# A linear-attention layer inside a twelve-layer kernel: one semaphore for two loads, the query turned earlier, a copy split over two engines and moved behind an exponential

## The chip, the cores and the metric

The kernel runs on one core of a Trainium2 chip. The metric is the device time of one execution in microseconds. The kernel is one program of twelve layers, run one after the other; the change touches only the tenth, `L3_xattn`.

## The reference

Twelve layers are added in turn to `x` of shape (8, 64, 256). The tenth is a linear attention of `x` (normalised) over a context `y` of shape (8, 1601, 256), with 16 heads of 16 channels, all in float32. Its mask-free core:

```python
def _L3_xattn_ref(x, y, Wq, bq, Wk, bk, Wv, bv, Wp, bp):
    q = softmax(_heads(x @ Wq.T + bq), axis=-1)
    k = softmax(_heads(y @ Wk.T + bk), axis=-1)
    v = _heads(y @ Wv.T + bv)
    k_cumsum = jnp.sum(k, axis=-2, keepdims=True)
    D_inv = 1.0 / jnp.sum(q * k_cumsum, axis=-1, keepdims=True)
    kv = jnp.einsum('bhnd,bhne->bhde', k, v)
    out = q + jnp.einsum('bhnd,bhde->bhne', q, kv) * D_inv
    return out.transpose(0, 2, 1, 3).reshape(B, T, C) @ Wp.T + bp
```

The softmax runs over the 16 channels of each head. `kv` needs the sum over all 1601 context rows of k times v.

## The kernel before

Each layer is a block with its own queue of instructions on every engine, ordered by semaphores, and closed by a barrier of all engines. The layer `l3_xattn` never projects the values of the context: it sums k (transposed) times the raw context with a column of ones, and multiplies this small sum with the value weights afterwards.

A batch has 1601 context rows: 13 tiles of 128 (the last of 65), in four groups of 4, 4, 4 and 1 tiles (`GROUPS`, `NG` = 4). With 8 batches there are `ALL` = 32 groups. Every engine runs the same loop over i = 0 to 37 (`ALL + LAG + 3`, with `LAG` = 3), in order of its own queue:

- TensorE (L2086): `keys(i)` projects group i from the feature-major context `cT` (L2041), then `sums(i - 3)` adds the group three back into banks 4 and 5 with the token-major context `ck` (L2055). One iteration after the last group of a batch has been summed, `turn_sums` transposes the copied sums (L2064); then `project_v` (L2074) and `attend` (L2083) follow, one per iteration. In iteration 2 the finished query is transposed (L2093).
- VectorE (L1953): adds the bias to the keys (L1918), takes the maximum per head (L1921), and for the group before sums the exponentials (L1927) and inverts the sums (L1928). The divided query (L1906 to L1908) follows group 0, the copy of the turned query (L1962) is in iteration 3. After a batch's sums it multiplies the block mask by the sum of keys (`k_by_ctx`, L1933), later `values` and `combine` (L1949 to L1951).
- GpSimd (L1980): subtracts the maximum of group i (L1984), then multiplies group i-1 by the inverse sums (L1989).
- ScalarE (L2000): in the iteration i = 4b+6 that ends a batch's sums, it first copies both halves of the sums from PSUM into `kg` (L2007), and then does the exponential of group i (L2010).
- SyncE (L1875): loads each batch into one of two slots. The feature-major load of batch b (L1880) waits until the keys of batch b-2 are projected; the token-major load (L532, and its last 65 rows, L533, in `load_ctx_tok`) waits until the sums of batch b-2 are complete (`ctx_summed`). Each kind of load and each slot has its own semaphore: `keys` waits for the first kind at a batch's first group, `sums` for the second. A batch's context is 1601 x 256 x 4 bytes, 1601 KB, in either layout.

Just ahead of the layer the weights of the next one (1024 KB) are put in the same DMA queue. TensorE waits for `kg_ready` before it starts the sums of the next batch, as these overwrite banks 4 and 5.

Of the kernel before, what the change touches and what calls it, by code (L numbers as in the profile page):

```python
# [8 lines left out]
B, S, D = 8, 64, 256  # L9
# [1775 lines left out]
def l3_xattn(L, nc, w, w_ready, at):  # L1785
# [8 lines left out]
    with ExitStack() as ctx:  # L1794
# [38 lines left out]
        q_ready = sem("q_ready")  # L1833
        q_turned = sem("q_turned")
        qT_ready = sem("qT_ready")
        feat_loaded = [sem("ctx_feat_loaded_%d" % n) for n in range(2)]
        tok_loaded = [sem("ctx_tok_loaded_%d" % n) for n in range(2)]
        one_ready = sem("one_ready")
        k_projected = sem("k_projected")
        k_taken = sem("k_taken")  # L1840
# [3 lines left out]
        k_summed = sem("k_summed")  # L1844
        k_ready = sem("k_ready")
        ctx_summed = sem("ctx_summed")
        kg_ready = sem("k_by_ctx_ready")
        G_turned = sem("G_turned")
        G_ready = sem("G_ready")
        kv_projected = sem("kv_projected")  # L1850
# [22 lines left out]
        with nc.Block() as block:  # L1873
            @block.sync
            def _(sp):  # L1875
                for b in range(B):
                    j = b % 2
                    if b >= 2:
                        sp.wait_ge(k_projected, NG * (b - 1))
                    sp.dma_start(cT[:, j, :, :], L.aps["ctx_feat"][b].rearrange("(k p) n -> p k n", p=P)  # L1880
                                 ).then_inc(feat_loaded[j], 16)
                    if b >= 2:
                        sp.wait_ge(ctx_summed, b - 1)
                    if b == 0:
                        sp.wait_ge(one_ready, 1)
                    load_ctx_tok(sp, ck[:, j, :, 0:D], L.aps["ctx_tok"][b], tok_loaded[j])

            @block.vector
            def _(dve):
# [38 lines left out]
                    nc.vector.reciprocal(per_head(gr, i), per_head(gr, i)).then_inc(k_summed, 1)  # L1928

                def k_by_ctx(b):  # L1930
                    dve.wait_ge(kg_ready, KT * b + KT)
                    for m in range(KT):
                        nc.vector.tensor_scalar(kcb[:, m, :], blk, kg[:, m, D:D + 1], None, ALU.mult  # L1933
                                                ).then_inc(kv_ready, 1)
# [18 lines left out]
                for i in range(ALL + LAG + 3):  # L1953
                    if i < ALL:
                        keys_taken(i)
                    if i == 0:
                        q_divided()
                    if 1 <= i <= ALL:
                        keys_summed(i - 1)
                    if i == 3:  # L1960
                        dve.wait_ge(q_turned, 1)
                        nc.vector.tensor_copy(qT[:, :, :], ps[:, 6:8, :]).then_inc(qT_ready, 1)  # L1962
                    done, g = divmod(i - LAG, NG)
                    if i >= LAG + NG - 1:
                        if g == NG - 1:
                            k_by_ctx(done)
                        if g == 1:
                            values(done - 1)
                        if g == 2:
                            combine(done - 1)  # L1970
# [21 lines left out]
            @block.scalar  # L1992
            def _(act):
                nc.scalar.preload_act_table_set("natural_log_exp_and_others")
                norm_scalar(L, act, ln_stats_ready, rstd_ready)
                act.wait_ge(zT_turned, 1)
                nc.scalar.activation(L.zT[:, 0, :], ps[:, 0, :], ACT.Copy).then_inc(zT_ready, 1)
                act.wait_ge(q_shifted, 1)
                nc.scalar.activation(q[:, :, :], q[:, :, :], ACT.Exp).then_inc(q_exp_ready, 1)
                for i in range(ALL + LAG + 3):  # L2000
                    done, g = divmod(i - LAG, NG)
                    if i >= LAG + NG - 1 and g == NG - 1:
                        act.wait_ge(ctx_summed, done + 1)
                        if done >= 1:
                            act.wait_ge(kv_ready, 3 * done)
                        for m in range(KT):
                            nc.scalar.activation(kg[:, m, :], ps[:, 4 + m, 0:D + 1], ACT.Copy).then_inc(kg_ready, 1)  # L2007
                    if i < ALL:
                        act.wait_ge(k_shifted, i + 1)
                        nc.scalar.activation(group_keys(i), group_keys(i), ACT.Exp).then_inc(k_exp_ready, 1)  # L2010
                    if i >= LAG + NG and g == 0:
                        act.wait_ge(G_turned, done)
                        nc.scalar.activation(GT[:, :, :], ps[:, 6, :].rearrange("p (a n) -> p a n", n=D), ACT.Copy
                                             ).then_inc(G_ready, 1)

            @block.tensor
            def _(pe):
# [12 lines left out]
                def keys(i):  # L2030
                    b, g = divmod(i, NG)
                    a, n, r = GROUPS[g]
                    if g == 0:
                        pe.wait_ge(feat_loaded[b % 2], 16 * (b // 2) + 16)
                    if i >= 2:
                        pe.wait_ge(k_taken, i - 1)
                    if i == 1:
                        pe.wait_ge(q_shifted, 1)
                    for u in range(n):
                        for k in range(KT):  # L2040
                            last = nc.tensor.matmul(group_psum(i)[:, u, :], cT[:, b % 2, k, (a + u) * P:(a + u) * P + r],  # L2041
                                                    wk[:, k, :], start=(k == 0), stop=(k == KT - 1))
                    last.then_inc(k_projected, 1)

                def sums(i):
                    b, g = divmod(i, NG)
                    a, n, r = GROUPS[g]
                    if g == 0 and b >= 1:
                        pe.wait_ge(kg_ready, KT * b)
                    if g == 0:  # L2050
                        pe.wait_ge(tok_loaded[b % 2], 32 * (b // 2) + 32)
                    pe.wait_ge(k_ready, i + 1)
                    for t in range(a, a + n):
                        for m in range(KT):
                            last = nc.tensor.matmul(ps[:, 4 + m, 0:D + 1], ks[0:r, b % 2, t, m * P:(m + 1) * P],  # L2055
                                                    ck[0:r, b % 2, t, :], start=(t == 0), stop=(t == CT - 1))
                    if g == NG - 1:
                        last.then_inc(ctx_summed, 1)

                def turn_sums(b):  # L2060
                    pe.wait_ge(kg_ready, KT * b + KT)
                    for f in range(KT):
                        for m in range(KT):
                            last = nc.tensor.transpose(ps[:, 6, f * D + m * P:f * D + (m + 1) * P],  # L2064
                                                       kg[:, m, f * P:(f + 1) * P], L.ident)
                    last.then_inc(G_turned, 1)
# [19 lines left out]
                for i in range(ALL + LAG + 3):  # L2086
                    if i < ALL:
                        keys(i)
                    if i == 2:
                        pe.wait_ge(q_ready, 1)  # L2090
                        for k in range(KT):
                            for t in range(NT):
# [1897 lines left out]
```

## Time and profile before

| What | us |
|---|---|
| Median of 3 runs | 3184.99 |
| All runs | 3181.54, 8406.69, 3184.99 |
| The profiled execution | 3181.54 |
| Its span, first to last instruction | 3179.8 |
| TensorE matmuls busy (88%) | 2795.1 |
| VectorE busy (52%) | 1643.3 |
| ScalarE busy (34%) | 1091.3 |
| GpSimd busy (16%) | 522.6 |
| Mean granted TensorE clock | 0.947 |

The layer `l3_xattn` lies between about 2774 and 3007 us of the span. Times below are microseconds from the span's start, a clock of 1.00 is 2.4 GHz and 0.50 is 1.2 GHz. A row of the timeline gives start, duration, engine, line, operation, what is written and read, and in brackets the idle time before it with what ended it. PE is TensorE, PEld its weight loads, DVE VectorE, ACT ScalarE, POOL GpSimd, SPq the queue of SyncE.

### The profile page before, as it was taken

How to read it: one execution, taken by the hardware profiler on the slowest of the kernel's cores; microseconds unless marked ns; L12 is line 12 of the kernel's file. 1: busy time of each engine (PE TensorE's matmuls, PEld its weight loads, DVE VectorE, ACT ScalarE, POOL GpSimd, SP SyncE). 2: the span in 40 equal slices, each digit the busy share in tenths (PEclk: the TensorE clock that was granted, in tenths of full speed). 3: DMA queues.
4: the chain of work that ended last, by engine and by line, in shares of the span. 5: the costliest groups of instructions: out<-in, count | busy, mean ns of one | idle time of the engine just before them, and what ended most of it. 6: DMA issues, size and time to landing. Idle time of an engine off the chain costs nothing. (4 is left out here: it accounts for less than half of the span.)

```text
span 3179.8 us, 43613 instructions
## 1 busy us (share of the span) xinstructions
PE 2795.1 (88%) x17456; PEld 1893.7 (60%) x17456; DVE 1643.3 (52%) x3618; ACT 1091.3 (34%) x1933; POOL 522.6 (16%) x280
## 2 busy tenths in 40 slices
PE   5899999999999998779999978998975689799876
PEld 2466666666666666545656535665962357688644
DVE  5556465655656443545555545763541250177563
ACT  2333333333333332225555436641321252211120
POOL 2112020202112000000000004761010041144200
PEclk8899999999999999889999989998987799899898
DMA  4123223131323211130100000115857338543001
GB/s 141 46 54 67 64 59 78 44 78 45 67 55 67 55 45 34 69 125 22 43 22 22 1 6 34 43 32 187 304 193 250 107 88 301 207 166 124 33 1 33
DMA packets 92096, 271.40 MB, mean 85 GB/s; under 512 B 7920, under 2 KB 57096, under 8 KB 85240
## 3 DMA queue, kind: packets, MB, share of 16 engines
q1 hardware_dynamic: 87896, 259.65, 26.9%
q0 software_dynamic: 2976, 8.13, 0.7%
q8 instruction: 138, 2.26, 0.3%
q10 hardware_dynamic: 1024, 0.86, 0.1%
q14 instruction: 62, 0.51, 0.1%
HBM read 256.64 MB, written 11.44 MB: 84 GB/s over the span
## 5 line engine op out<-in xcount | busy, mean ns | idle before, releaser
L1375 PE MATMUL L_xattn_bank<-L_xattn_keys_tok,L_xattn_probsT 119*128 119x257 f32 (+1 forms) x1792 | 451.5, 392 | 9.2 <-ACT L_xattn_probsT L1211 0.4
L1312 PE MATMUL L_xattn_wide<-L_xattn_keys_feat,weights_a 128*128 128x512 f32 (+2 forms) x1024 | 382.9, 517 | 1.3 <-DVE L_xattn_k_rnorm L1024 0.7
L1375 PEld LDWEIGHTS L_xattn_bank<-L_xattn_keys_tok,L_xattn_probsT 119*128 119x128 f32 (+1 forms) x1792 | 320.0, 190 | 96.1 <-issue 33.1
L1312 PEld LDWEIGHTS L_xattn_wide<-L_xattn_keys_feat,weights_a 128*128 128x128 f32 x1024 | 190.4, 191 | 151.8 <-issue 125.4
L1020 DVE COPY L_xattn_k_normed<-L_xattn_wide 128x833 f32<-128x833 f32 (+1 forms) x128 | 131.3, 1026 | 227.6 <-PE L_xattn_wide L1312 227.6
L2313 DVE TENSOR_TENSOR_SCAN L_attn_state<-L_attn_decay,L_attn_banks 128x1024 f32<-128x1024 f32 x80 | 182.7, 2286 | 69.6 <-PE L_attn_banks L2516 61.6
L1590 DVE CUSTOM_DVE_ANT_0 L_xattn_scores<-L_xattn_banks,L_xattn_mask 128x512 f32<-128x512 f32 (+1 forms) x256 | 131.5, 570 | 151.8 <-issue 151.8
L1126 POOL TENSOR_TENSOR L_xattn_keys_tok<-L_xattn_keys_tok,weights_a 119x1792 f32<-119x1792 f32 (+2 forms) x24 | 61.1, 2547 | 850.3 <-DVE L_xattn_keys_tok L965 850.3
L2419 POOL TENSOR_TENSOR L_attn_state<-L_attn_state,L_attn_C_rows 128x1024 f32<-128x1024 f32 x80 | 188.8, 2362 | 70.1 <-DVE L_attn_state L2313 70.1
L1205 ACT ACTIVATE L_xattn_scores<-L_xattn_scores,L_xattn_neg_max 128x833 f32<-128x833 f32 x128 | 119.6, 982 | 205.9 <-DVE L_xattn_neg_max L1045 205.9
L2516 PEld LDWEIGHTS L_attn_banks<-L_attn_B_diagonal,L_attn_dt_u_tok 128*128 128x128 f32 x1280 | 150.4, 193 | 66.3 <-issue 64.7
L1040 DVE CUSTOM_DVE_ANT_0 L_xattn_scores<-L_xattn_wide,L_xattn_mask_row 128x833 f32<-128x833 f32 x128 | 126.4, 1022 | 108.7 <-issue 108.7
L1656 ACT ACTIVATE L_xattn_probsT<-L_xattn_banks 128x512 f32<-128x512 f32 (+1 forms) x208 | 122.7, 597 | 163.6 <-PE L_xattn_banks L1728 163.6
L1211 ACT ACTIVATE L_xattn_probsT<-L_xattn_bank 119x512 f32<-119x512 f32 x128 | 76.4, 597 | 276.5 <-PE L_xattn_bank L1352 276.5
L3405 PE MATMUL L_ffn_banks<-L_ffn_slot_features,L_ffn_expert_w 128*128 128x128 f32 x1440 | 167.8, 277 | 3.0 <-DVE x_tok L3235 3.0
L2516 PE MATMUL L_attn_banks<-L_attn_B_diagonal,L_attn_dt_u_tok 128*128 128x128 f32 x1280 | 165.2, 283 | 3.9 <-ACT L_attn_B_diagonal L2375 3.9
L3405 PEld LDWEIGHTS L_ffn_banks<-L_ffn_slot_features,L_ffn_expert_w 128*128 128x128 f32 x1440 | 165.0, 193 | 3.8 <-DVE x_tok L3235 3.7
L1030 DVE TENSOR_TENSOR L_xattn_k_normed<-L_xattn_k_scale,L_xattn_k_normed 128x834 f32<-128x834 f32 x128 | 155.7, 1258 | 2.5 <-DMA L_xattn_k_scale<-L_xattn_k_scale_rows 2.5
L1728 PE MATMUL L_xattn_banks<-const,L_xattn_scores 128*128 128x128 f32 (+1 forms) x832 | 134.2, 288 | 24.7 <-DVE L_xattn_V L1581 10.7
L2406 POOL TENSOR_TENSOR L_attn_D_diagonal<-const,weights_a 128x256 f32<-128x256 f32 x2 | 1.2, 613 | 821.6 <-POOLq L3952 821.6
L1728 PEld LDWEIGHTS L_xattn_banks<-const,L_xattn_scores 128*128 128x128 f32 (+1 forms) x832 | 88.8, 142 | 79.3 <-issue 45.8
L1664 ACT ACTIVATE L_xattn_scores<-L_xattn_scores,L_xattn_neg_max 128x1601 f32<-128x1601 f32 x64 | 103.5, 1618 | 92.8 <-DVE L_xattn_neg_max L1593 92.8
(503 smaller groups left out, 4648.1 us busy)
## 6 DMA issues: line engine op xcount, KB each, us to landing
L_xattn_k_scale<-L_xattn_k_scale_rows SPq DMA_DIRECT2D x128, 417.0 KB, 5.0
L_xattn_ctx_feat<-in_ctx_feat SPq DMA_DIRECT2D x24, 1601.0 KB, 10.7
L_ffn_expert_w<-in_x_L_ffn SPq DMA_DIRECT2D x16, 2056.0 KB, 7.9
L_ffn_expert_w<-in_x_L_ffn SPq DMA_DIRECT2D x15, 1028.0 KB, 6.2
L_ffn_expert_w<-in_x_L_ffn SPq DMA_DIRECT2D x15, 1024.0 KB, 5.9
L_attn_C_rows<-L_attn_c_rows SPq DMA_DIRECT2D x48, 256.0 KB, 3.2
L_xattn_ctx_tok<-in_ctx_tok SPq DMA_DIRECT2D x8, 1536.0 KB
L_xattn_ctx_tok_and_one<-in_ctx_tok SPq DMA_DIRECT2D x8, 1536.0 KB
```

Source lines behind the costliest of these rows:

```text
L1020: nc.vector.tensor_copy(kn[:, s % 2, a:a + n], ps).then_inc(k_copied, 1)
L1030: nc.vector.tensor_tensor(k, spread[:, 2 * x:2 * x + 2, :], k, ALU.mult).then_inc(kn_ready, 1)
L1040: nc.vector.tensor_tensor_reduce(sc2[:, h, 0:HALF], ps, mrow[b % 2][:, :], 1.0, -3.0e38, ALU.add, ALU.max, mx[:, h:h + 1]).then_inc(s_take ...
L1312: last = nc.tensor.matmul(wide[:, 2 * h + c, 0:n], wk[:, k, p * P:(p + 1) * P], xnT[b % 2][:, k, a:a + n], start=(k == 0), stop=(k == KT - 1))
L1375: last = nc.tensor.matmul(bS[:, 0:D + 1], pT[0:r, c, a, :, :].rearrange("p h q -> p (h q)"), xn[b % 2][0:r, t, :], start=(i == 0), stop=(i ...
L1590: nc.vector.tensor_tensor_reduce(sc[:, j, a:a + n], ps[:, j, 0:n], mk[:, a:a + n], 1.0, -3.0e38, ALU.add, ALU.max, mx[:, j, c:c + 1]).then ...
L1656: nc.scalar.activation(pT[0:r, i % RING, :, :], ps[0:r, 6 + n % 2, :].rearrange("p (a n) -> p a n", n=P), ACT.Copy).then_inc(pT_ready, 1)
L1728: last = nc.tensor.transpose(ps[0:r, 6 + n % 2, j * P:(j + 1) * P], sc[:, j, t * P:t * P + r], L.ident)
L2313: nc.vector.tensor_tensor_scan(h[:, p % RING, :, :].rearrange("p m n -> p (m n)"), dA[:, p % RING, :, :].rearrange("p m n -> p (m n)"), ba ...
L2419: nc.gpsimd.tensor_tensor(state, state, C[:, g % C_RING, :].unsqueeze(1) .broadcast_to([P, 2, N]), ALU.mult).then_inc(hC_ready, 1)
L2516: last = nc.tensor.matmul(banks[:, i + j, t * P:(t + 1) * P], duT[d][:, t, m * P:(m + 1) * P], diag[:, g % DIAG_RING, t, :], start=True, s ...
L3405: last = nc.tensor.matmul(bank[:, c, :], w1[:, k, f:f + P], xT[:, j % 2, k, :], start=(k == 0), stop=(k == KT - 1))
```

## The change

Four edits, all in `l3_xattn`:

1. `keys` and `sums` no longer wait for separate semaphores: all loads of a slot count on one, and `keys` waits, at a batch's first group, for both the feature-major and the token-major load. `sums` waits for none.
2. The copy of the sums is split: ScalarE copies the first half, VectorE the second (ahead of its block products), each with its own semaphore; who waited for `kg_ready` waits for both.
3. On ScalarE the exponential of group i stands ahead of the copy in an iteration that has both.
4. TensorE transposes the query in iteration 0 instead of 2, and VectorE copies it in iteration 1 instead of 3.

```diff
--- before.py
+++ after.py
@@ -1833,8 +1833,7 @@
         q_ready = sem("q_ready")
         q_turned = sem("q_turned")
         qT_ready = sem("qT_ready")
-        feat_loaded = [sem("ctx_feat_loaded_%d" % n) for n in range(2)]
-        tok_loaded = [sem("ctx_tok_loaded_%d" % n) for n in range(2)]
+        loaded = [sem("ctx_loaded_0"), sem("ctx_loaded_1")]
         one_ready = sem("one_ready")
         k_projected = sem("k_projected")
         k_taken = sem("k_taken")
@@ -1844,7 +1843,8 @@
         k_summed = sem("k_summed")
         k_ready = sem("k_ready")
         ctx_summed = sem("ctx_summed")
-        kg_ready = sem("k_by_ctx_ready")
+        kg_act = sem("kg_act_ready")
+        kg_dve = sem("kg_dve_ready")
         G_turned = sem("G_turned")
         G_ready = sem("G_ready")
         kv_projected = sem("kv_projected")
@@ -1878,12 +1878,12 @@
                     if b >= 2:
                         sp.wait_ge(k_projected, NG * (b - 1))
                     sp.dma_start(cT[:, j, :, :], L.aps["ctx_feat"][b].rearrange("(k p) n -> p k n", p=P)
-                                 ).then_inc(feat_loaded[j], 16)
+                                 ).then_inc(loaded[j], 16)
                     if b >= 2:
                         sp.wait_ge(ctx_summed, b - 1)
                     if b == 0:
                         sp.wait_ge(one_ready, 1)
-                    load_ctx_tok(sp, ck[:, j, :, 0:D], L.aps["ctx_tok"][b], tok_loaded[j])
+                    load_ctx_tok(sp, ck[:, j, :, 0:D], L.aps["ctx_tok"][b], loaded[j])
 
             @block.vector
             def _(dve):
@@ -1928,7 +1928,10 @@
                     nc.vector.reciprocal(per_head(gr, i), per_head(gr, i)).then_inc(k_summed, 1)
 
                 def k_by_ctx(b):
-                    dve.wait_ge(kg_ready, KT * b + KT)
+                    dve.wait_ge(ctx_summed, b + 1)
+                    nc.vector.tensor_copy(kg[:, 1, :], ps[:, 5, 0:D + 1]).then_inc(kg_dve, 1)
+                    dve.wait_ge(kg_dve, b + 1)
+                    dve.wait_ge(kg_act, b + 1)
                     for m in range(KT):
                         nc.vector.tensor_scalar(kcb[:, m, :], blk, kg[:, m, D:D + 1], None, ALU.mult
                                                 ).then_inc(kv_ready, 1)
@@ -1957,7 +1960,7 @@
                         q_divided()
                     if 1 <= i <= ALL:
                         keys_summed(i - 1)
-                    if i == 3:
+                    if i == 1:
                         dve.wait_ge(q_turned, 1)
                         nc.vector.tensor_copy(qT[:, :, :], ps[:, 6:8, :]).then_inc(qT_ready, 1)
                     done, g = divmod(i - LAG, NG)
@@ -1998,16 +2001,15 @@
                 act.wait_ge(q_shifted, 1)
                 nc.scalar.activation(q[:, :, :], q[:, :, :], ACT.Exp).then_inc(q_exp_ready, 1)
                 for i in range(ALL + LAG + 3):
+                    if i < ALL:
+                        act.wait_ge(k_shifted, i + 1)
+                        nc.scalar.activation(group_keys(i), group_keys(i), ACT.Exp).then_inc(k_exp_ready, 1)
                     done, g = divmod(i - LAG, NG)
                     if i >= LAG + NG - 1 and g == NG - 1:
                         act.wait_ge(ctx_summed, done + 1)
                         if done >= 1:
                             act.wait_ge(kv_ready, 3 * done)
-                        for m in range(KT):
-                            nc.scalar.activation(kg[:, m, :], ps[:, 4 + m, 0:D + 1], ACT.Copy).then_inc(kg_ready, 1)
-                    if i < ALL:
-                        act.wait_ge(k_shifted, i + 1)
-                        nc.scalar.activation(group_keys(i), group_keys(i), ACT.Exp).then_inc(k_exp_ready, 1)
+                        nc.scalar.activation(kg[:, 0, :], ps[:, 4, 0:D + 1], ACT.Copy).then_inc(kg_act, 1)
                     if i >= LAG + NG and g == 0:
                         act.wait_ge(G_turned, done)
                         nc.scalar.activation(GT[:, :, :], ps[:, 6, :].rearrange("p (a n) -> p a n", n=D), ACT.Copy
@@ -2031,7 +2033,7 @@
                     b, g = divmod(i, NG)
                     a, n, r = GROUPS[g]
                     if g == 0:
-                        pe.wait_ge(feat_loaded[b % 2], 16 * (b // 2) + 16)
+                        pe.wait_ge(loaded[b % 2], 48 * (b // 2) + 48)
                     if i >= 2:
                         pe.wait_ge(k_taken, i - 1)
                     if i == 1:
@@ -2046,9 +2048,8 @@
                     b, g = divmod(i, NG)
                     a, n, r = GROUPS[g]
                     if g == 0 and b >= 1:
-                        pe.wait_ge(kg_ready, KT * b)
-                    if g == 0:
-                        pe.wait_ge(tok_loaded[b % 2], 32 * (b // 2) + 32)
+                        pe.wait_ge(kg_act, b)
+                        pe.wait_ge(kg_dve, b)
                     pe.wait_ge(k_ready, i + 1)
                     for t in range(a, a + n):
                         for m in range(KT):
@@ -2058,7 +2059,8 @@
                         last.then_inc(ctx_summed, 1)
 
                 def turn_sums(b):
-                    pe.wait_ge(kg_ready, KT * b + KT)
+                    pe.wait_ge(kg_act, b + 1)
+                    pe.wait_ge(kg_dve, b + 1)
                     for f in range(KT):
                         for m in range(KT):
                             last = nc.tensor.transpose(ps[:, 6, f * D + m * P:f * D + (m + 1) * P],
@@ -2086,7 +2088,7 @@
                 for i in range(ALL + LAG + 3):
                     if i < ALL:
                         keys(i)
-                    if i == 2:
+                    if i == 0:
                         pe.wait_ge(q_ready, 1)
                         for k in range(KT):
                             for t in range(NT):
```

## Rows read from the trace of the kernel before

**Rows 1.** A window: length, busy PE, PEld, DVE, ACT, POOL, clock, DMA, GB/s.

```profile
2850.00:2900.00 50.00, 50.00 (x251) 43.35 (x249) 38.49 (x50) 9.69 (x16) 25.44 (x16) 1.00 0.38 132
```

**Rows 2.** Waits: who waited for whom: us, times, longest.

```profile
PEld L_xattn_banks L2055 <- ACT L_xattn_k_by_ctx L2007: 2.4, 7, 0.3
```

**Rows 3.** Timeline, hand-over from one batch's sums to the next batch.

```profile
2870.05 3.67 PE L2041 MATMUL L_xattn_banks<-weights_b,L_xattn_ctx_feat 128*128 128x256 f32 x16
...
2873.76 1.23 DVE L1918 TENSOR_TENSOR L_xattn_k_tok<-L_xattn_banks,weights_b 128x1024 f32<-128x1024 f32 x1 [1.29 <-PE L_xattn_banks L2041]
...
2874.62 0.37 SPq L532 DMA_DIRECT2D L_xattn_ctx_tok_and_one<-in_ctx_tok  x1
...
2874.62 0.66 ACT L2007 ACTIVATE L_xattn_k_by_ctx<-L_xattn_banks 128x257 f32<-128x257 f32 x2 [3.10 <-PE L_xattn_banks L2055]
...
2875.01 1.22 DVE L1921 TENSOR_REDUCE L_xattn_group_max<-L_xattn_k_tok 128x64 f32<-128x1024 f32 x1
...
2875.03 0.77 SPq L533 DMA_DIRECT2D L_xattn_ctx_tok_and_one<-in_ctx_tok  x1
...
2875.34 3.74 PE L2055 MATMUL L_xattn_banks<-L_xattn_ctx_tok_and_one,L_xattn_k_tok 128*128 128x257 f32 x16
...
2875.84 0.37 SPq L1880 DMA_DIRECT2D L_xattn_ctx_feat<-in_ctx_feat  x1
...
2876.32 1.94 POOL L1984 TENSOR_TENSOR L_xattn_k_tok<-L_xattn_k_tok,L_xattn_group_max 128x1024 f32<-128x1024 f32 x1 [3.99 <-DVE L_xattn_group_max L1921]
...
2877.87 2.36 DVE L1933 TENSOR_SCALAR L_xattn_k_sum_block<-const,L_xattn_k_by_ctx 128x128 f32<-128x128 f32 x2
...
2878.28 1.06 ACT L2010 ACTIVATE L_xattn_k_tok<-L_xattn_k_tok 128x1024 f32<-128x1024 f32 x1 [3.00 <-POOL L_xattn_k_tok L1984]
...
2879.35 3.62 PE L2041 MATMUL L_xattn_banks<-weights_b,L_xattn_ctx_feat 128*128 128x256 f32 x16
```

**Rows 4.** One feature-major load: the issue at 2875.84, and its time to landing.

```profile
L1880 SPq DMA_DIRECT2D L_xattn_ctx_feat<-in_ctx_feat x1: 368/368/368, 2875.8 to 2875.8; - x1
...
DMA to landing us min/median/max: 11.0/11.0/11.0
```

**Rows 5.** Last token-major load: its tail's issue; a window at its end.

```profile
L533 SPq DMA_DIRECT2D L_xattn_ctx_tok_and_one<-in_ctx_tok x8: 765/765/7938, 2775.8 to 2949.7; - x8
...
2957.00:2957.50 0.50, 0.50 (x4) 0.42 (x4) 0.37 (x1) 0.29 (x1) 0.05 (x1) 1.00 0.04 12
```

**Rows 6.** Another layer: timeline and windows around a TensorE gap.

```profile
2496.55 8.08 PE L741 MATMUL L_xattn_banks<-L_xattn_ctx_tok,L_xattn_probsT 128*64 128x256 f32 x52 [4.37 <-DMA L_xattn_ctx_tok<-in_ctx_tok]
...
2500.00:2501.00 1.00, 1.00 (x8) 0.68 (x6) 0.00 (x0) 0.00 (x0) 0.00 (x0) 0.50 0.00 0
...
2502.00:2503.00 1.00, 1.00 (x14) 0.70 (x11) 0.00 (x0) 0.00 (x0) 0.00 (x0) 1.00 0.00 0
```

**Rows 7.** Timeline and a window of the layer's start.

```profile
2775.00:2787.00 12.00, 10.88 (x36) 7.30 (x37) 5.37 (x17) 2.19 (x4) 0.00 (x0) 0.75 1.02 365
...
2785.31 3.62 PE L2041 MATMUL L_xattn_banks<-weights_b,L_xattn_ctx_feat 128*128 128x256 f32 x16
...
2789.24 1.22 DVE L1918 TENSOR_TENSOR L_xattn_k_tok<-L_xattn_banks,weights_b 128x1024 f32<-128x1024 f32 x1
...
2793.46 1.35 DVE L1908 TENSOR_TENSOR L_xattn_q_tok<-L_xattn_q_tok,L_xattn_q_group 128x1024 f32<-128x1024 f32 x1
...
2796.39 1.04 PE L2093 MATMUL L_xattn_banks<-const,L_xattn_q_tok 128*128 128x128 f32 x8
...
2801.25 5.39 PE L2055 MATMUL L_xattn_banks<-L_xattn_ctx_tok_and_one,L_xattn_k_tok 128*128 128x257 f32 x16 [2.96 <-POOL L_xattn_k_tok L1989]
...
2806.48 3.62 PE L2041 MATMUL L_xattn_banks<-weights_b,L_xattn_ctx_feat 128*128 128x256 f32 x16
```

**Rows 8.** Timeline of the layer's end.

```profile
2979.74 3.74 PE L2055 MATMUL L_xattn_banks<-L_xattn_ctx_tok_and_one,L_xattn_k_tok 128*128 128x257 f32 x16 [0.68 <-POOL L_xattn_k_tok L1989]
...
2990.56 0.48 DVE L1933 TENSOR_SCALAR L_xattn_k_sum_block<-const,L_xattn_k_by_ctx 128x128 f32<-128x128 f32 x2
```

## Prediction

> **What bounds the kernel now.** I read the windows first: is the stage full, and of what? In its steady part TensorE is busy 50.00 of 50 us at full granted clock, VectorE 38.49, ScalarE 9.69 [rows 1]. So work taken off other engines buys nothing there, and each microsecond that TensorE newly waits is added to the end. Then the waits: the only regular wait of TensorE inside the loop is that of the sums' first weight load for ScalarE's copy of the last batch's sums, seven times, 2.4 us in all [rows 2]. That is all the change could gain. Then the timeline of one batch, to see what stands between the copy and its consumers [rows 3]; one batch stands for the seven hand-overs.
>
> **Edit 1, ScalarE's copy goes behind the exponential.** In iteration i=4b+6 ScalarE now does the exponential of group i and only then copies the first half of the sums of batch b; TensorE waits for that copy before it starts the next batch's sums. Follow the batch of [rows 3]:
> - The keys of that iteration end at 2873.7 (2870.05 + 3.67). VectorE adds the bias at 2873.76, takes the maximum from 2875.01, GpSimd subtracts from 2876.32 to 2878.26, ScalarE's exponential runs 2878.28 to 2879.34.
> - Before, the copies ran at 2874.62, and the sums started at 2875.34. Now the one copy left on ScalarE (0.33, half of the 0.66 of two) ends at 2879.34 + 0.33 = 2879.7, and the sums start at about 2879.75.
> - New wait: 2879.75 - 2875.34 = 4.4 us. Nothing fills it, as TensorE's queue is in order: behind the waiting sums stand the transposes of the sums and the next batch's keys.
> It can't be made up: the chain starts at the end of keys that TensorE itself has just computed, and VectorE, GpSimd and ScalarE are each idle before their step of it. It occurs in seven hand-overs (b=0 to 6; after the last batch no exponential is left): 7 x 4.4 = 30.8 us.
>
> **Edit 2, the second copy goes to VectorE.** It is queued where VectorE's block products began, at 2877.87 [rows 3]. The trace has no such copy on VectorE; bounds are ScalarE's 0.33 and VectorE's 1.22 for four times the elements [rows 3]. I take 0.4, so it is done at 2878.3, and at the upper bound at 2879.1, under ScalarE's 2879.7 either way: 0 us. VectorE's two block products then start at about 2879.7, not 2877.87; late next is its bias add for the following short group, by about 0.6 us, whose sums are three iterations away: 0. After the last batch the copy waits behind VectorE's combine until 2990.56 [rows 8], where ScalarE's two copies were over by then: up to +0.4. Against that, the 0.68 us wait for GpSimd in the last keys-free iteration [rows 8] vanishes behind the stall just before it. Together -0.3.
>
> **Edit 3, one semaphore for both loads.** Keys of batch b now wait for the token-major load too, which only the sums need. From b=2 on, that load is issued when the sums of batch b-2 end: 2874.62, its small tail 2875.03 [rows 3]. The keys of b started at 2879.35, 4.7 us later. How long does it take? No landing is shown for it. Lower bound: the last one, with nothing behind it, was issued at 2949.3, its tail at 2949.7, and its traffic ends at about 2957.5 [rows 5]: 8.2 us, so 2882.8 here. Upper bound: the feature load issued behind it at 2875.84 lands after 11.0 us, at 2886.8 [rows 4]. Alone this would cost 3.5 to 7.5 us a batch. But edit 1 moves the keys back: sums from 2879.75 for 3.9 us, then the transposes, gives 2883.8 at full clock, 2885.5 with the slow clock below. So the load is hidden behind the other stall at its lower bound, and sticks out by 1.3 to 3.0 us six times (8 to 18) at the upper. I take the lower bound, 0, as the token load is ahead of the feature load in the same queue.
> The Trainium skill (DMA: Bandwidth & Descriptors, "Queues, rings and completion order") says that each engine takes a queue's descriptors in ring order, though completion isn't first-in first-out per issuer. By that rule the sum is the same 0, and the case of the upper bound is the rival below; no run here shows the landing.
>
> **Edit 3 at the start.** The first keys (start 2785.31 [rows 7]) now wait for the first token load, third in the queue behind 1024 KB of weights and 1601 KB of features. From 2775 to 2787 the queue moved 365 GB/s x 12 us = 4.38 MB [rows 7]; the three make 4.33 MB, so the tokens land at about 2787.5 to 2788: keys of group 0 end at 2791.5 (full clock) to 2793.3 (half clock), not 2788.9. VectorE was busy with q until 2789.24 anyway [rows 7], so 2.3 to 4.1 us count.
>
> **Edit 4, q is turned in iteration 0.** TensorE now waits after the first keys until q is divided. VectorE gets there only after it has taken and maximised group 0 (2.5 us) and has summed, inverted and multiplied q (3.1): before, this multiply started at 2793.46 and took 1.35, to 2794.8 [rows 7]. With edit 3 it is 2797.1 to 2798.8. Then 8 transposes (2.0 us at half clock, 1.04 at full), group 1's keys 3.6, so they end at 2802 to 2804.3, where before TensorE had computed two groups by 2796.4. From there the chain to the first ready keys is 6.3 us: bias add and maximum 2.5, sum and reciprocal of group 0 on VectorE beside GpSimd's subtraction (1.93), then GpSimd's multiply (1.94). First sums: 2808.5 to 2810.7, against 2801.25 [rows 7]. They took 5.39 us there at half clock; I let them off a part of that, so keys of batch 1 start 6 to 9 later than 2806.48. Moving VectorE's copy of the turned q (1.16 us) two iterations forward falls in this slack. Lower bound without edit 3's part: 4. I take 8.5.
>
> **The clock.** TensorE has been at 2.4 GHz through the steady part; what do 4.4 us of idling do? Nearest row: 4.37 us of waiting for a load at 2496.55, after which the granted clock was 0.50 until about 2501, and 1.00 from 2502 [rows 6]. Low over 4.5 busy us, that cost 2.2. The gap of 2.96 us before the first sums was followed by 16 matmuls in 5.39 us, where others take 3.74 [rows 3, 7]: 1.65. Lower bound: part of the low stretch falls in the idle time, 0.8. I take 1.7 each: 7 x 1.7 = 11.9, with 5.6 and 15.8 as ends.
>
> **Sum**, against the profiled execution (3181.54, span 3179.8; the median of the runs shown is 3184.99, 3.4 above, one run of three lies far off): 30.8 + 0 - 0.3 + 0 + 8.5 + 11.9 = +50.9, so 3232.4. Half of the 3.4 goes on top: 3234. That is 1.5% slower.
>
> **Rivals.**
> - The load is late as well (upper bound of edit 3): +8 to +18, up to 3252. For it: feature load right behind, 11.0 us. Against: order of issue, and the 8.2 us. The point from which it decides is a landing later than 2885.5. Chance 0.13.
> - The clock holds, or comes back inside the idle time: 11.9 becomes about 3, and the start loses less: 3222. Against it both rows of gaps. Chance 0.08.
> - Longer low stretches, with two of the known length per stall (3.4 each): +12, 3246. Chance 0.05.
> - Other side, not slower: the exponential isn't what ScalarE's copy waits for, because GpSimd's subtraction runs early enough. It decides from a subtraction that ends before 2873.9 (2875.34 less the exponential's 1.06 and the copy's 0.33); in [rows 3] it ends at 2878.26, and its input at 2876.23. Then the split copy saves up to 7 x 0.34 = 2.4 and only the start costs: 3182 to 3192. Chance 0.03.
> - Main case, 3234 with 3222 to 3246 as its own range: 0.71.
>
> **Range and chances.** 3213 (30.8 + start 4 - 0.3, clock near 0 at the lower end) to 3256 (load at its upper bound with the slow clock) holds more than 8 in 10. Two per cent, about what a measurement of this kernel tells from no change, is 63.7 us, or 3248.7: half of the late-load case (0.06), a part of the longer low stretches (0.02) and the tail of the main case (0.03) lie above: slower 0.11. Faster by 2% would need more idle TensorE time than the whole stage has: 0.01. Same 0.88.
>
> **What would show it.** In the changed profile's waits: the sums' weight load waits for ScalarE's copy seven times at about 4.4 us (step of edit 1); keys of batches 2 to 7 wait for nothing, or up to 3 us for a load (edit 3); the q transposes follow a gap of 5 to 6 us (edit 4); the granted clock shows 0.5 stretches in each batch. Batch period 24.9 + 4.4 + 1.7 = 31 us. I am wrong if the sums don't wait, if keys wait for more than 3 us, or if the clock stays at 1.0.

## The result and the profile after

The changed kernel takes 3239.35 us, median of four runs (3234.41 to 3240.38), against 3183.26 of the kernel before (3180.61 to 8406.69, four runs). The ratio is 1.0176, with a 95% interval of 1.0156 to 1.0196: slower by 1.8%, inside the two per cent that the prediction had set as its bound. 3234 was forecast. Nothing on record explains the one run of 8406.69 us; the median does not hang on it.

| In the profile | Before | After |
|---|---|---|
| The profiled execution, us | 3181.54 | 3242.19 |
| Span, us | 3179.8 | 3240.4 |
| Layer, from its first matmul to its addition to `x` | 2774.93 to 3004.25: 229.3 | 2783.07 to 3064.79: 281.7 |
| TensorE matmuls busy, us | 2795.1 | 2822.7 |
| Mean granted clock | 0.947 | 0.938 |

The layer is 52.4 us longer, and what follows it is as long as before (175.6 us from that addition to the end of the span in both). The other 8.1 us of the profiles' difference lie ahead of the layer, in code that is the same. They are scatter: over the thirteen profiles of this study the layer's first matmul starts between 2773.6 and 2786.3 us. So in what follows the length of the layer in a profile carries the small comparisons, and the ratio of the timed runs stands beside it. It is one execution each, and holds 2 or 3 us of luck of its own: the clock falls at somewhat different places from profile to profile, in the layer's last microseconds too.

The waits of the changed kernel in the layer (who waited for whom: us in total, times, longest), to be held against [rows 2]:

```profile
PEld L_xattn_banks L2056 <- ACT L_xattn_k_by_ctx L2012: 32.6, 7, 4.7
PE L_xattn_banks L2056 <- ACT L_xattn_k_by_ctx L2012: 29.5, 7, 4.2
...
PE L_xattn_banks L2095 <- DVE L_xattn_q_tok L1908: 5.7, 1, 5.7
...
PE L_xattn_banks L2043 <- DMA L_xattn_ctx_tok_and_one<-in_ctx_tok: 4.0, 1, 4.0
...
PE L_xattn_banks L2056 <- POOL L_xattn_k_tok L1992: 2.2, 1, 2.2
```

Four waits, and the first carries the result: the sums (now L2056) wait seven times for ScalarE's copy (L2012), 4.2 us each. The keys wait once for the token-major load, at the start, and never again. The timeline of one hand-over, which answers to [rows 3], and the issue of the next batch's load:

```profile
2905.33 1.03 PE L2043 MATMUL L_xattn_banks<-weights_b,L_xattn_ctx_feat 128*65 128x256 f32 x4
2905.53 0.37 SPq L532 DMA_DIRECT2D L_xattn_ctx_tok_and_one<-in_ctx_tok  x1
...
2907.22 1.93 POOL L1987 TENSOR_TENSOR L_xattn_k_tok<-L_xattn_k_tok,L_xattn_group_max 128x1024 f32<-128x1024 f32 x1 [3.98 <-DVE L_xattn_group_max L1921]
...
2908.77 0.36 DVE L1932 COPY L_xattn_k_by_ctx<-L_xattn_banks 128x257 f32<-128x257 f32 x1
...
2909.19 1.06 ACT L2006 ACTIVATE L_xattn_k_tok<-L_xattn_k_tok 128x1024 f32<-128x1024 f32 x1 [6.75 <-POOL L_xattn_k_tok L1987]
2910.15 0.37 ACT L2012 ACTIVATE L_xattn_k_by_ctx<-L_xattn_banks 128x257 f32<-128x257 f32 x1
...
2910.57 5.23 PE L2056 MATMUL L_xattn_banks<-L_xattn_ctx_tok_and_one,L_xattn_k_tok 128*128 128x257 f32 x16 [4.21 <-ACT L_xattn_k_by_ctx L2012]
...
2916.08 3.62 PE L2043 MATMUL L_xattn_banks<-weights_b,L_xattn_ctx_feat 128*128 128x256 f32 x16
...
2936.23 0.37 SPq L532 DMA_DIRECT2D L_xattn_ctx_tok_and_one<-in_ctx_tok  x1
```

GpSimd's subtraction, ScalarE's exponential and then the copy stand one behind the other, and the sums start as the copy ends. VectorE's copy was over 1.4 us earlier. The period, the time from one batch to the next, is 2936.23 - 2905.53 = 30.70 us from load to load, where it was 24.89. The 5.81 us more are 4.2 us of idle time and 1.6 us by which the 16 matmuls behind it are slow (5.23 against 3.63 elsewhere). The windows over them (length, busy us of each engine, granted clock, DMA share, GB/s) show 1.2 GHz for most of the first, and 2.4 GHz again in the second:

```profile
2910.60:2913.90 3.30, 3.30 (x8) 2.67 (x9) 3.12 (x6) 0.42 (x1) 1.07 (x3) 0.54 1.09 400
2914.10:2917.00 2.90, 2.90 (x17) 2.53 (x16) 0.00 (x0) 0.60 (x1) 1.73 (x1) 1.00 0.63 249
```

The start, against [rows 7]:

```profile
2796.88 5.41 PE L2043 MATMUL L_xattn_banks<-weights_b,L_xattn_ctx_feat 128*128 128x256 f32 x16 [4.04 <-DMA L_xattn_ctx_tok_and_one<-in_ctx_tok]
...
2807.95 1.97 PE L2095 MATMUL L_xattn_banks<-const,L_xattn_q_tok 128*128 128x128 f32 x8 [5.67 <-DVE L_xattn_q_tok L1908]
...
2820.56 5.42 PE L2056 MATMUL L_xattn_banks<-L_xattn_ctx_tok_and_one,L_xattn_k_tok 128*128 128x257 f32 x16 [2.16 <-POOL L_xattn_k_tok L1992]
...
2825.82 3.62 PE L2043 MATMUL L_xattn_banks<-weights_b,L_xattn_ctx_feat 128*128 128x256 f32 x16
```

From the layer's first matmul (2783.07) to the keys of batch 1 it is 42.75 us, before 2806.48 - 2774.93 = 31.55: 11.2 us more. With seven periods of 5.81 (40.7) and about 0.5 in the tail that makes the 52.4.

### The profile page after: what moved, and what is told of

The parts are those of the page before. It is cut to its first block and busy times, and to the rows that moved or that the text cites. A ratio compares the mean times of both kernels' runs of the same rounds, so it can differ in the third digit from the quotient of the medians.

```text
span 3240.4 us, 43628 instructions
## 1 busy us (share of the span) xinstructions
PE 2822.7 (87%) x17456; PEld 1910.0 (59%) x17456; DVE 1634.3 (50%) x3626; ACT 1088.7 (34%) x1925; POOL 522.3 (16%) x280
## 5 line engine op out<-in xcount | busy, mean ns | idle before, releaser
L2056 PE MATMUL L_xattn_banks<-L_xattn_ctx_tok_and_one,L_xattn_k_tok 128*128 128x257 f32 (+1 forms) x416 | 108.5, 416 | 31.6 <-ACT L_xattn_k_by_ctx L2012 29.5
```

## The experiments

All but the changed kernel, whose times are those of the result, were timed in three rounds beside the kernel before, whose median was 3185 to 3186 us in these. "Layer" is the length defined above.

| Kernel | Layer, us | Against before | Median, us | Ratio (95%) |
|---|---|---|---|---|
| before | 229.3 | | 3185.4 | |
| changed | 281.7 | +52.4 | 3239.4 | 1.0176 (1.0156 to 1.0196) |
| only the order on ScalarE | 275.7 | +46.4 | 3229.0 | 1.0135 (1.0113 to 1.0157) |
| only the split copy | 268.7 | +39.4 | 3223.2 | 1.0120 (1.0103 to 1.0137) |
| only the shared semaphore | 263.9 | +34.6 | 3222.1 | 1.0110 (1.0087 to 1.0133) |
| only the early query | 233.7 | +4.4 | 3188.6 | 1.0015 (1.0001 to 1.0028) |
| changed, order undone | 274.3 | +45.0 | 3232.7 | 1.0143 (1.0120 to 1.0166) |
| changed, semaphore undone | 279.9 | +50.6 | 3235.2 | 1.0153 (1.0132 to 1.0174) |
| changed, query undone | 276.7 | +47.4 | 3232.0 | 1.0137 (1.0113 to 1.0161) |
| changed, order and semaphore undone | 270.6 | +41.3 | 3225.0 | 1.0123 (1.0099 to 1.0148) |
| changed, gap filled | 274.3 | +45.0 | 3230.5 | 1.0129 (1.0107 to 1.0151) |
| changed, order undone, gap filled | 263.4 | +34.1 | 3217.8 | 1.0104 (1.0087 to 1.0121) |
| before, start's gap filled | 226.3 | -3.0 | 3182.8 | 0.9992 (0.9981 to 1.0002) |

**Each part alone on the kernel before.** The order, with both copies left on ScalarE:

```diff
+                    if i < ALL:
+                        act.wait_ge(k_shifted, i + 1)
+                        nc.scalar.activation(group_keys(i), ..., ACT.Exp).then_inc(k_exp_ready, 1)
                     done, g = divmod(i - LAG, NG)
                     if i >= LAG + NG - 1 and g == NG - 1:
                         ...
-                    if i < ALL:
-                        ...
```

> The kernel before with ScalarE's exponential put ahead of the copies of the sums, and nothing else; both copies stay on ScalarE. Theory: the sums wait for exponential plus two copies, about 4.2 + 0.3 us, seven times, plus 1.6 us of slow clock each: 7 x 6.1 = 43 more than the kernel before, 3226. Rival (the order only bites together with the shared semaphore or the split): under 10 more.

Measured +46.4 in the layer and +44 in the medians, where 43 was expected; its waits name ScalarE's copy, at 31.4 us in seven:

```profile
PE L_xattn_banks L2055 <- ACT L_xattn_k_by_ctx L2010: 31.4, 7, 4.5
```

The order is enough by itself for nearly the whole loss, so the theory stands and the rival falls. The slow clock was not the same each time, though: behind seven equal gaps of 4.48 us the 16 matmuls took between 5.22 and 6.79 us.

The shared semaphore:

```diff
-        feat_loaded = ...
-        tok_loaded = ...
+        loaded = [sem("ctx_loaded_0"), sem("ctx_loaded_1")]
...
-                        pe.wait_ge(feat_loaded[b % 2], 16 * (b // 2) + 16)
+                        pe.wait_ge(loaded[b % 2], 48 * (b // 2) + 48)
...
-                        pe.wait_ge(tok_loaded[b % 2], 32 * (b // 2) + 32)
```

> The kernel before with one semaphore for both loads of a slot, and nothing else. Theory: with nothing else to hide it, the keys of batches 2 to 7 wait for the token-major load, 3.5 us or more each, and a slow-clock stretch of up to 1.6 us follows where the idle time is long enough; the first keys wait 4 us, of which 2 to 4 count: 3 + 6 x (3.5 to 5.1) = 24 to 34 more, 3207 to 3217. Rival (the load lands in 4.7 us): 3 us more, 3186. Rival (it lands only with the feature-major load behind it, after 12 us): 6 x 9 = 54 more.

Here the load's wait comes into the open. Its waits, and one batch of its timeline (issue of the load, then the keys that wait for it):

```profile
PEld L_xattn_banks L2040 <- DMA L_xattn_ctx_tok_and_one<-in_ctx_tok: 24.7, 7, 3.9
PE L_xattn_banks L2040 <- DMA L_xattn_ctx_tok_and_one<-in_ctx_tok: 22.8, 7, 3.7
```

```profile
2898.24 0.37 SPq L532 DMA_DIRECT2D L_xattn_ctx_tok_and_one<-in_ctx_tok  x1
...
2906.79 5.41 PE L2040 MATMUL L_xattn_banks<-weights_b,L_xattn_ctx_feat 128*128 128x256 f32 x16 [3.66 <-DMA L_xattn_ctx_tok_and_one<-in_ctx_tok]
```

The keys that wait for the load start 8.6 us after its issue (7.3 to 8.6 over the six batches), and the keys behind the gap are slow again in all but one of the seven. +34.6 in the layer and +37 in the medians are a little over the upper end of the 24 to 34 expected. The rival by which the load lands only with the one queued behind it, after 12 us, falls. The Trainium skill's rule (DMA: Bandwidth & Descriptors, "Queues, rings and completion order") that an engine takes a queue's descriptors in ring order agrees with these 7.3 to 8.6 us.

The early query alone:

```diff
-                    if i == 2:
+                    if i == 0:
                         pe.wait_ge(q_ready, 1)
...
-                    if i == 3:
+                    if i == 1:
                         dve.wait_ge(q_turned, 1)
```

> The kernel before with the query transposed in iteration 0 and copied in iteration 1, and nothing else. Theory: TensorE idles about 5.9 us before the transposes, and the slow clock follows: first sums 4 to 6 us later, 3188. Rival: hidden in the gap of 3 us that TensorE had before its first sums anyway, under 2 us.

+4.4 in the layer, with a wait of 5.9 us for the divided query. The total is as expected, but partly by luck: the first sums come 6.3 us later (32.65 us after the layer's first matmul instead of 26.32), a little more than the 4 to 6, and the end of the layer gives 2.0 back, where the granted clock was 0.86 over the last 12 us, against 0.58 in the kernel before. The medians differ by 3.4, and their interval (0.3 to 9 us) does not rule the rival out by itself; the later first sums do.

The split copy alone:

```diff
-                        for m in range(KT):
-                            nc.scalar.activation(kg[:, m, :], ps[:, 4 + m, 0:D + 1], ACT.Copy).then_inc(kg_ready, 1)
+                        nc.scalar.activation(kg[:, 0, :], ps[:, 4, 0:D + 1], ACT.Copy).then_inc(kg_act, 1)
...
+                    dve.wait_ge(ctx_summed, b + 1)
+                    nc.vector.tensor_copy(kg[:, 1, :], ps[:, 5, 0:D + 1]).then_inc(kg_dve, 1)
```

> The kernel before with the copy of the sums split over ScalarE and VectorE, and nothing else. From the run that kept the split copy and the early query (layer 270.6 us long, against 233.7 with the early query alone): the sums wait 2.9 us for VectorE's copy, seven times, and the slow clock adds up to 3.3 us each: 3183 + 37 = 3220, layer 266. Rival (that run's loss belongs to the pair of early query and split copy): 3185.

+39.4 in the layer and +38 in the medians, against 37 expected; the rival falls. The copy itself takes 0.36 us, but stands in VectorE's queue behind the maximum, the sum and the reciprocal of its iteration. Its timeline, with that reciprocal:

```profile
2961.18 0.55 DVE L1929 RECIPROCAL L_xattn_group_rsum<-L_xattn_group_rsum 128x64 f32<-128x64 f32 x1
2961.65 0.36 DVE L1933 COPY L_xattn_k_by_ctx<-L_xattn_banks 128x257 f32<-128x257 f32 x1
...
2962.11 6.58 PE L2059 MATMUL L_xattn_banks<-L_xattn_ctx_tok_and_one,L_xattn_k_tok 128*128 128x257 f32 x16 [2.88 <-issue]
```

"Issue" means that the profile names no releaser, but the matmuls start 0.1 us after VectorE's copy ends, and ScalarE's half was over at 2958.80, 3.3 us before. The seven waits make 20.1 us, so about half of the 39 is idle time and the rest the slow clock behind it.

**Parts taken back from the changed kernel.** First the order (the two pieces on ScalarE changed back, copy first, still one copy on each engine):

> The changed kernel with edit 3 of the change taken back alone (ScalarE copies its half of the sums before the exponential again); shared semaphore, split copy and early query stay. Theory (two waits overlap in the changed kernel, and only the longer counts): the 7 waits of 4.2 us and their slow-clock stretches (1.6 us each, batch period 30.7 against 24.9) go, 7 x 5.8 = 41 less, but the keys of batches 2 to 7 then come up 4.7 us after the token-major load was issued and wait for its landing, 3.5 us or more, six times, with a slow clock after it: 6 x 5.1 = 31 back, so about 3229. Rival (the parts simply add, the load is early enough anyway): 3239 - 41 = 3198, and keys wait for no load after the first batch.

Both were wrong: 3232.7. Taking the order back gives only 7.4 us of the layer. The keys wait for no load after the first batch (so the theory's second half fails), yet the 41 us aren't won (so the rival fails too). What takes the place of ScalarE's wait is VectorE's copy, 2.9 us seven times, which I had not put into this expectation. In its timeline the matmuls behind that shorter gap are slower, in the last four of the seven hand-overs, than those behind the longer one:

```profile
2964.42 6.55 PE L2056 MATMUL L_xattn_banks<-L_xattn_ctx_tok_and_one,L_xattn_k_tok 128*128 128x257 f32 x16 [2.88 <-issue]
```

The period settles at 30.7 us as before. The first three hand-overs were cheaper, behind the same gap:

```profile
2846.85 5.39 PE L2056 MATMUL L_xattn_banks<-L_xattn_ctx_tok_and_one,L_xattn_k_tok 128*128 128x257 f32 x16 [2.88 <-issue]
...
2876.38 3.71 PE L2056 MATMUL L_xattn_banks<-L_xattn_ctx_tok_and_one,L_xattn_k_tok 128*128 128x257 f32 x16 [2.88 <-issue]
```

So in one kernel the same 2.88 us of idle time cost nothing more (3.71), 1.7 us more (5.39) and 2.8 us more (6.55). The same with separate semaphores as well:

> The changed kernel with the order on ScalarE and the separate semaphores both taken back: what is left is the split copy and the early query. Theory: early query 4 to 6 us more than the kernel before; the split copy now waits for VectorE, which is free only after the maximum and the sum of its group, later than ScalarE's two copies were (2877.9 against 2875.3 in the trace of before): the sums wait about 2.9 us instead of 0.3, seven times, 18 to 20 more, and up to 7 x 1.6 if the clock falls. So 3183 + 5 + 19 to 30 = 3207 to 3218. Rival (the split copy costs nothing, as the prediction has it): 3188.

The waits are as expected (20.1 us in seven), the layer 270.6, so +36.9 over the early query alone, more than the 19 to 30, and the median of 3225 lies above the 3207 to 3218. The rival falls. The period is 30.8 at the end; 2.9 of wait less the 0.3 of before leave 3.3 us a batch to the slow clock.

The semaphore alone:

> The changed kernel with separate semaphores for the two loads again; all else stays. Theory: the load is hidden behind the copy's wait in every batch but the first, so only the first keys come earlier, by 4 us of idle time and a part of a slow-clock stretch: VectorE is busy with the query till then anyway, so 3 to 6 us less, 3233 to 3236, and the batch period stays 30.7. Rival (the load's wait is inside the 4.2 us as well, or delays each batch): the period falls, 20 us less or more.

1.8 us of the layer: the keys of batch 1 come 5.0 us earlier (37.76 after the first matmul instead of 42.75), but two of its first periods (from sums to sums) are 32.3 and 31.5 instead of 30.7, before they settle at 30.9, because the slow clock lasts longer behind the same gap:

```profile
2834.74 6.78 PE L2059 MATMUL L_xattn_banks<-L_xattn_ctx_tok_and_one,L_xattn_k_tok 128*128 128x257 f32 x16 [4.21 <-ACT L_xattn_k_by_ctx L2013]
```

In no batch does TensorE wait for a load, and the copy's wait is 29.5 us in seven here too. So the load was hidden behind the copy's wait in every batch but the first.

The query alone:

> The changed kernel with the query transposed in iteration 2 and copied in iteration 3 again; all else stays. Theory: the idle gap of 5.7 us before the transposes goes, and with it a slow-clock stretch; the first sums come 6 to 7 us earlier: 3232 to 3234. Rival (the start is bound by VectorE's chain over the query whatever TensorE does): less than 2 us, 3238.

5.0 us less in the layer and 7 in the medians. The first sums come 5.2 us earlier, a little short of the theory's 6 to 7; the rival of less than 2 us falls.

**Is the slow clock the rest?** Unneeded matmuls into a free bank fill the gap.

```diff
                     if g == 0 and b >= 1:
+                        keep_busy(L, ps[:, 6, :], 6)
                         pe.wait_ge(kg_act, b)
```

> The changed kernel, with six unneeded matmuls (128x512, into bank 6, which is free then) ahead of TensorE's wait for the copied sums, 7 times. They take 3.6 us and lie inside the 4.2 us in which TensorE idles. Theory (the idle gap lets the clock fall, which costs 1.6 us a batch): the granted clock stays at 1.00 through the batches and the period falls from 30.7 to 29.1, so 7 x 1.6 = 11 less, 3228. Rival (the 16 matmuls after the gap are slow for another reason, the queue or the semaphores): no change, 3239.

The timeline (each of the six shows as two records), and a window over the first sums:

```profile
2901.09 5.31 PE L204 MATMUL L_xattn_banks<-const 128*128 128x512 f32 x12
...
2906.24 3.63 PE L2057 MATMUL L_xattn_banks<-L_xattn_ctx_tok_and_one,L_xattn_k_tok 128*128 128x257 f32 x16
```

```profile
2905.60:2908.90 3.30, 3.30 (x15) 2.52 (x14) 3.04 (x6) 0.42 (x1) 1.07 (x3) 1.00 1.08 401
```

The clock stays at 1.00, and the sums' matmuls take 3.63 us right behind. I had sized the filler wrongly: six took 5.3 us, not 3.6, and so 0.8 us more than the copy needed. The period is 29.88, not the 29.1 expected: 1.6 us of clock gained, 0.8 given back. The layer is 7.4 us shorter; 5.7 of that are the seven hand-overs, the rest the clock at its start and end. The rival, that the matmuls are slow for another reason than the clock, falls.

With the order undone the gap is 2.9 us, and three such matmuls fit it:

```diff
                     if g == 0 and b >= 1:
+                        keep_busy(L, ps[:, 6, :], 3)
                         pe.wait_ge(kg_act, b)
```

> The changed kernel with ScalarE's copy ahead of the exponential again, and three unneeded matmuls (128x512, bank 6) ahead of the wait for the copied sums, seven times. They take 2.6 of the 2.9 us in which TensorE idles. Theory (a wait of 2.9 us costs 5.8 us a batch because two slow-clock stretches follow it): the clock stays at 1.00; the keys then start 7.6 us after the token-major load's issue, 0.9 us before it lands (8.5 us in the run with the shared semaphore alone), so TensorE waits 0.9 us for the load in each batch from the third on. Period 24.9 + 2.6 + 0.9 = 28.4 to 28.7, against 30.7: 3218, and the load's wait is seen. Rival (the period is set by something else at 30.7): no change, 3232.

```profile
2897.29 0.37 SPq L532 DMA_DIRECT2D L_xattn_ctx_tok_and_one<-in_ctx_tok  x1
...
2897.96 2.74 PE L204 MATMUL L_xattn_banks<-const 128*128 128x512 f32 x6
...
2901.00 3.71 PE L2057 MATMUL L_xattn_banks<-L_xattn_ctx_tok_and_one,L_xattn_k_tok 128*128 128x257 f32 x16 [0.30 <-issue]
...
2904.98 3.62 PE L2043 MATMUL L_xattn_banks<-weights_b,L_xattn_ctx_feat 128*128 128x256 f32 x16
```

Period 27.85, layer 263.4 against 274.3: against the settled 30.7, 2.9 us a batch come back though the sums start 3.7 us after the load's issue in both, so the rival falls, and in that kernel the slow clock costs as much as the wait. The load's wait that I expected does not appear: the keys start 7.7 us after its issue (2904.98 - 2897.29) and wait for nothing. So the load was done within 7.7 us here. The median of 3217.8 meets the 3218 expected, but the sum behind that number held a wait of 0.9 us a batch that did not come.

The same trick on the kernel before:

```diff
+                    if i == LAG:
+                        keep_busy(L, ps[:, 4, :], 3)
```

> The kernel before with three unneeded matmuls (128x512, bank 4, which the sums overwrite) ahead of the first sums, where TensorE idles 3.0 us, and nothing else. Theory: the clock stays at 1.00, the first 16 matmuls of the sums take 3.7 instead of 5.4 us, and the layer is 1.7 us shorter: 227.6 against 229.3, and 3181.5, which three rounds cannot tell from 3183. Rival: the stretch falls a few us later instead, no gain.

```profile
2808.44 3.71 PE L2055 MATMUL L_xattn_banks<-L_xattn_ctx_tok_and_one,L_xattn_k_tok 128*128 128x257 f32 x16 [0.39 <-POOL L_xattn_k_tok L1989]
```

The first sums take 3.71 us instead of the 5.39 of [rows 7]: the 1.7 us expected. The layer is 3.0 shorter; 0.9 of that lies ahead of the filler and isn't its doing. The timed runs cannot tell it from the kernel before (0.9981 to 1.0002). It is the only version that comes out at or below it.

## Why the prediction was right, and where its sizes were off

The numbers of the edits are those of the prediction: its edit 1 is the third of the list of changes, its edit 3 the first.

- Edit 1 (order on ScalarE): 4.4 us seven times forecast, 4.2 measured, by the forecast chain. Right, and shown by the order alone.
- Edit 2 (copy on VectorE): 0 forecast under ScalarE's cover, with 0.4 for the copy; 0.36 measured, and it ends 1.4 us ahead of ScalarE's. But the prediction only said that the cover holds, not what the edit costs without it. Alone it is 39 us of the layer, nearly as much as edit 1, as its place in VectorE's queue is 2.9 us late, and the slow clock behind that wait costs about as much again.
- Edit 3 (shared semaphore): in the batches 0, by the lower bound of 8.2 us for the load; 0 measured, as the keys come up 10.5 us after the load's issue. But 8.2 was no lower bound: by the traces' records of semaphore updates, the load's last increment comes 7.1 to 7.7 us after its issue in the changed kernel, and 8.2 to 9.0 in the kernel before (batches 2 to 7 of each). With the cover gone the edit costs 35 us.
- Edit 3 at the start and edit 4: 8.5 forecast, 11.2 measured. This is the term that was mis-sized. The first token load landed 13.8 us after the layer's first matmul, where the sum over the traffic gave 12.6 to 13.1 (2787.5 to 2788, less 2774.93). The 16 matmuls of group 1's keys took 4.4 us and not 3.6 (the granted clock was 0.83 over them), so the first sums started 37.5 us after the layer's first matmul, where the forecast has 33.6 to 35.8 (2808.5 to 2810.7, less 2774.93). And the allowance that the first sums' matmuls would partly escape the slow clock was wrong: they took 5.42 us again. The wait for the query, 5.7 us, was as forecast.
- The clock: 1.7 a batch forecast, 1.6 measured, in each of seven batches. The filled gap shows it. That it was 1.6 each time is partly luck: with the semaphores separate, the same gap of 4.21 us was followed by 3.2 and 2.4 us of slow clock in two batches (periods of 32.3 and 31.5).
- Sum: +50.9 against +52.4 in the layer: the waits and the clock were forecast 2.0 us too large, the start 2.7 and the end 0.8 too small. The medians differ by 56; the layers ahead scatter by more than the rest. The range's lower end of 3213 is 3 us under its own terms (3181.54 + 30.8 + 4 - 0.3 = 3216); nothing hangs on it.

The rivals: the late load, the clock that holds, and the exponential that isn't waited for are all ruled out by the profile. Longer low stretches, which had 0.05, did not come in the hand-overs of the changed kernel, but in some or most of those of the kernels with the order undone, with the semaphores separate, with the order alone and with the split copy alone.

Where the effects overlap is the lesson of the sum. The four parts alone add up to 46.4 + 39.4 + 34.6 + 4.4 = 125 us in the layer; together they make 52.4, because three of them are waits of the same hand-over. Both copies are awaited at one instruction, where only the later counts, and the load's time runs while TensorE waits there. So taking back the order, the semaphore or the query by itself gives 7, 2 and 5 us of the layer. The split copy was not taken back by itself.

## What to carry to other kernels

When an engine is busy all the time, ask of each new wait which engine's queue the awaited instruction stands in, and behind what: a 0.4 us copy cost 39 us here because of what was ahead of it. Cost each edit with its cover and without: waits at one place hide each other, so undoing a single one proves little, and each part alone on the old kernel shows its price. Count the slow-clock stretch behind a gap as a part of the gap's price, and as a range: behind equal gaps it was 0 to 2.8 us here in one kernel.

## What the runs showed that was not expected

A shorter gap can cost more than a longer one. Behind 4.2 us of idle time in the changed kernel the 16 matmuls took 5.2 us, behind 2.9 us in the one with its order undone they came to take 6.6, and both kernels settle at a period of 30.7 us. The length of the gap alone does not set the price: behind 2.88 us they took from 3.71 to 6.57 us in one kernel, behind 4.21 us from 5.2 to 6.8 in two. That it is the clock is shown by the windows of the kernel with the split copy alone, where the sums start at 2962.11 and the clock is at 0.50 from 2963 to 2966:

```profile
2963.00:2966.00 3.00, 3.00 (x8) 2.35 (x8) 2.96 (x5) 0.41 (x2) 1.53 (x2) 0.50 1.08 381
2966.00:2969.00 3.00, 3.00 (x13) 2.41 (x13) 0.65 (x2) 0.12 (x1) 1.93 (x1) 0.68 0.87 347
2969.00:2972.00 3.00, 3.00 (x17) 2.64 (x16) 0.00 (x0) 0.60 (x1) 0.00 (x0) 1.00 0.03 11
```

and by the filled gap of 2.9 us, which took 2.9 us off the period. Why the low stretch is longer behind the shorter gap stays open.

Nor was it expected that the token-major load lands earlier where the sums are held back. By the same records of semaphore updates it lands 6.8 to 7.7 us after its issue in batches 2 to 7 of the nine kernels in which the sums start 3 us or more behind that issue, and 8.0 to 9.0 us after it, but for one load at 7.3, in the four in which they start 0.7 us behind it (before, its start filled, the early query alone, the shared semaphore alone). The filled gaps have the early landing with TensorE busy, so it isn't TensorE's idling that makes it; what does stays open.
